# Fusion of pre-norm attention and a mixture of experts: half folds among the normalised tiles, the attention bias added by GpSimd, 6656 columns cast ahead

### Which function is being tuned?

```python
x = x + attention(layernorm(x))      # x: [8, 2048, 1024] float32
x = x + experts(layernorm(x))

def attention(x):
    q = tanh(x @ W_charge.T + b_charge)[..., 0]
    phi_c = mags * q[..., None] ** arange(5)
    shell = x @ W_shell.T + b_shell
    shell = shell / maximum(norm(shell), 1e-12)
    proj = shell @ omega.T + rff_bias
    phi_s = concatenate([cos(proj), sin(proj)]) * rff_scale
    phi = (phi_c[..., :, None] * phi_s[..., None, :]).reshape(b, n, -1) @ W_combine.T
    logits = einsum('bnd,bmd->bnm', phi, phi) * T / temp        # T: decay with distance
    attn = softmax(where(causal, logits, -inf))
    V = x @ W_v.T + b_v
    return einsum('bnm,bmd->bnd', attn, V) @ W_out.T + b_out

def experts(x):                      # 16 experts, the best 2 of each token, hidden width 512
    y = sum over e of gatew[:, e] * ((silu(x @ w1[e].T + b1[e]) * (x @ w3[e].T + b3[e])) @ w2[e].T + b2[e])
    hs = silu(x @ sw1.T + sb1) * (x @ sw3.T + sb3)              # shared, width 1024
    return y + hs @ sw2.T + sb2
```

### What does the change do?

The fold of each of the eight chunks is issued in two halves, between which the norms and projections stand, and the first begins right behind the last transposes. The folded bias is computed on all 128 partitions, among the last two transposed tiles, and copied to SBUF; GpSimd adds it to the 16 tiles of x, and the bias matmuls of the value tiles go. Norms use the banks of the charge and shell products. Two of the four feature products move behind value tiles 0 and 3, and row scores, key scores and maxima stand three tiles later, so that the last row scores and maxima run beside the first attended tiles. The fold weights are loaded from the fifth x piece on. 6656 columns are cast ahead, and 1536 gathered as float32; the cast of expert 12 moves behind the second shared weights. Value tiles 0, 1, 12 and 13 lie elsewhere. The last shared weights are requested one block later, and the two gathers of each token tile at the end are awaited one by one.

```diff
-AHEAD, AHEAD_DMAS = 7168, 4
+AHEAD, AHEAD_DMAS = 6656, 4
...
+    beff_bc = fmB[:, 0:2048].bitcast(F32)
+
     def vpp(kt):
+        if kt < 2:
+            return warena[:, 4096 + kt * 1024: 5120 + kt * 1024]
+        if kt in (12, 13):
+            return fmB[:, (kt - 12) * 1024:(kt - 11) * 1024]
         return fmB[:, kt * 1024:(kt + 1) * 1024] if kt < 12 else warena[:, kt * 1024 - 8192: kt * 1024 - 7168]
...
+    MAX_BESIDE = {7: 0, 8: 1, 12: 2}
+
     def keys_beside(tt):
-        c, r = divmod(tt, 4)
-        return [(c - 1, c * r + i) for i in range(c)]
+        first = [(0, tt - 7)] if 7 <= tt < 11 else []
+        second = [(1, 2 * (tt - 8) + i) for i in range(2)] if 8 <= tt < 12 else []
+        third = [(2, 3 * (tt - 12) + i) for i in range(3)] if tt >= 12 else []
+        return first + second + third
...
-        for t0, t1 in X_PIECES[:-2]:
+        for t0, t1 in X_PIECES[:5]:
             e.wait_ge(landed(f"x{t0}"), 16)
         e.dma_start(out=wo_t.rearrange("p (a b) -> p a b", b=2048),
                     in_=W["woT"].rearrange("p (a b) -> p a b", b=2048)).then_inc(landed("woT"), 16)
         for q in range(4):
+            t0, t1 = X_PIECES[5 + q]
+            if q % 2 == 0:
+                e.wait_ge(landed(f"x{t0}"), 16)
             e.dma_start(out=wv_nat[:, q * 2048:(q + 1) * 2048], in_=W["wv"][:, q * 2048:(q + 1) * 2048]
                         ).then_inc(landed(f"wv{q}"), 16)
-        for t0, t1 in X_PIECES[-2:]:
-            e.wait_ge(landed(f"x{t0}"), 16)
+        e.wait_ge(landed(f"x{X_PIECES[6][0]}"), 16)
+        e.wait_ge(landed(f"x{X_PIECES[8][0]}"), 16)
...
@@ -412,13 +424,18 @@
 
         for x in range(0, 11):
             cast_ahead(x)
+        e.wait_ge(*dve.of("beff1"))
+        for tt in range(NTT):
+            xs = xres[:, tt * D:(tt + 1) * D]
+            e.wait_ge(*dve.of("lnm", 1, tt))
+            e.tensor_tensor(xs, xs, beff_bc, ALU.add).then_inc(*pool.tick("xbias", tt))
         e.wait_ge(*pe.of("pv", 11))
         cast_shared(0)
-        for x in range(11, 13):
+        for x in range(11, 12):
             cast_ahead(x)
         e.wait_ge(*pe.of("pv", NTT - 1))
         cast_shared(1)
-        for x in range(13, NE):
+        for x in range(12, NE):
...
-            if s == NBLK - 3:
-                e.wait_ge(*pe.of("bh", s, 1))
+            if s == NBLK - 2:
+                e.wait_ge(*pe.of("bh", NBLK - 3, 1))
...
-                                                                         axis=0)).then_inc(landed(f"yt{r}"), 16)
+                                                                         axis=0)).then_inc(landed(f"yt{r}_{c}"), 16)
...
 
 
-        e.wait_ge(*pool.of("idbf"))
-        for s in range(20):
-            if s < NTT:
-                if s >= 2:
-                    e.wait_ge(*act.of("lnev", 1, s - 2))
-                ln_transpose(1, s)
-            if s % 4 == 1 and 5 <= s:
-                c = (s - 5) // 4
-                e.wait_ge(*act.of("lnev", 1, 4 * c + 3))
-                if c == 0:
-                    e.wait_ge(*dve.of("ev_sq"))
-                if c >= 2:
-                    e.wait_ge(*act.of("evac", c - 2))
-                group((psA, psB)[c % 2][:, :], [(wsq[:, dc * 128:(dc + 1) * 128], lnT(dc, c * 512, (c + 1) * 512))
-                                                for dc in range(NDC)]).then_inc(*pe.tick("shq", c))
-            if s % 4 == 3 and 7 <= s:
-                c = (s - 7) // 4
-                e.wait_ge(*act.of("sqr", c))
-                if c >= 1:
-                    e.wait_ge(*dve.of("n2m", c - 1))
-                group(psF[0:64, :], [(ones_f[0:64, :], kbuf[c % 2][0:64, :])]).then_inc(*pe.tick("n2", c))
-
+        def shell_charge(c):
+            e.wait_ge(*act.of("lnev", 1, 4 * c + 3))
+            if c == 0:
+                e.wait_ge(*dve.of("ev_sq"))
+            if c >= 2:
+                e.wait_ge(*dve.of("n2m", c - 2))
+            group((psA, psB)[c % 2][:, :], [(wsq[:, dc * 128:(dc + 1) * 128], lnT(dc, c * 512, (c + 1) * 512))
+                                            for dc in range(NDC)]).then_inc(*pe.tick("shq", c))
+
+        def norms(c):
+            e.wait_ge(*act.of("sqr", c))
+            group((psA, psB)[c % 2][0:64, :], [(ones_f[0:64, :], kbuf[c % 2][0:64, :])]).then_inc(*pe.tick("n2", c))
+
+        def bias_rows(half):
+            bank = pair("b", 0)[half]
+            if half == 0:
+                e.wait_ge(landed("woT"), 16)
+                e.wait_ge(landed("bo"), 16)
+                e.wait_ge(*dve.of("ev_small"))
+            at = half * 512
+            group(bank[:, :], [(ones1[0:1, :], bout_row[:, at:at + 512])], final=False)
+            group(bank[:, :], [(bv_col[:, m:m + 1].broadcast_to([128, 128]),
+                                wo_t[:, m * 1024 + at: m * 1024 + at + 512]) for m in range(8)],
+                  first=False).then_inc(*pe.tick("beff", half))
...
-        def fold(dc):
+        def fold(dc, half):
             pc, pd = pair("w", dc)
-            if dc == 0:
-                e.wait_ge(landed("woT"), 16)
-            if dc % 2 == 0:
-                e.wait_ge(landed(f"wv{dc // 2}"), 16)
-            if dc == 1:
-                e.wait_ge(*dve.of("n2m", 3))
-            if dc >= 2:
-                e.wait_ge(*pair_freed("w", dc))
-            group2(pc[:, :], pd[:, :], [wv_nat[:, dc // 2 * 2048 + m * 256 + dc % 2 * 128: dc // 2 * 2048 + m * 256 + dc % 2 * 128 + 128]
-                    for m in range(8)],
-                   [wo_t[:, m * 1024: m * 1024 + 512] for m in range(8)],
-                   [wo_t[:, m * 1024 + 512:(m + 1) * 1024] for m in range(8)]).then_inc(*pe.tick("wvo", dc))
-
+            if half == 0:
+                if dc % 2 == 0:
+                    e.wait_ge(landed(f"wv{dc // 2}"), 16)
+                if dc == 1:
+                    e.wait_ge(*dve.of("beff1"))
+                if dc >= 2:
+                    e.wait_ge(*pair_freed("w", dc))
+            ms = range(half * 4, half * 4 + 4)
+            m = group2(pc[:, :], pd[:, :],
+                       [wv_nat[:, dc // 2 * 2048 + m * 256 + dc % 2 * 128: dc // 2 * 2048 + m * 256 + dc % 2 * 128 + 128]
+                        for m in ms],
+                       [wo_t[:, m * 1024: m * 1024 + 512] for m in ms],
+                       [wo_t[:, m * 1024 + 512:(m + 1) * 1024] for m in ms], first=half == 0, final=half == 1)
+            if half == 1:
+                m.then_inc(*pe.tick("wvo", dc))
+
...
+        shell_charge(3)
+        fold(0, 0)
+        norms(3)
         proj(0)
+        fold(0, 1)
         proj(1)
-        fold(0)
-        fold(1)
+        fold(1, 0)
+        fold(1, 1)
+        fold(2, 0)
+        fold(2, 1)
         proj(2)
-        fold(2)
+        fold(3, 0)
+        fold(3, 1)
+        proj(3)
+        fold(4, 0)
+        fold(4, 1)
         phi(0)
-        fold(3)
-        proj(3)
+        fold(5, 0)
+        fold(5, 1)
+        fold(6, 0)
+        fold(6, 1)
         phi(1)
-        fold(4)
-        fold(5)
-        phi(2)
-        fold(6)
-        fold(7)
-        pc, pd = pair("b", 0)
-        e.wait_ge(*pair_freed("b", 0))
-        e.wait_ge(landed("bo"), 16)
-        group2(pc[0:1, :], pd[0:1, :], [bv_col[:, m:m + 1] for m in range(8)],
-               [wo_t[:, m * 1024: m * 1024 + 512] for m in range(8)],
-               [wo_t[:, m * 1024 + 512:(m + 1) * 1024] for m in range(8)],
-               pre_c=[(ones1[0:1, 0:1], bout_row[:, 0:512])],
-               pre_d=[(ones1[0:1, 0:1], bout_row[:, 512:1024])]).then_inc(*pe.tick("beff"))
-        phi(3)
+        fold(7, 0)
+        fold(7, 1)
...
+            if tt == 3:
                 e.wait_ge(landed("cmask"), 16)
             for dc in range(NDC):
-                e.matmul(pc[:, :], lnT(dc, tt * 128, (tt + 1) * 128), wvo(dc)[:, 0:512], start=dc == 0, stop=False)
-                e.matmul(pd[:, :], lnT(dc, tt * 128, (tt + 1) * 128), wvo(dc)[:, 512:1024], start=dc == 0, stop=False)
+                e.matmul(pc[:, :], lnT(dc, tt * 128, (tt + 1) * 128), wvo(dc)[:, 0:512],
+                         start=dc == 0, stop=dc == NDC - 1)
+                m = e.matmul(pd[:, :], lnT(dc, tt * 128, (tt + 1) * 128), wvo(dc)[:, 512:1024],
+                             start=dc == 0, stop=dc == NDC - 1)
+                if dc == NDC - 1:
+                    m.then_inc(*pe.tick("vp", tt))
...
-            if tt == 0:
-                e.wait_ge(*dve.of("beff1"))
-            e.matmul(pc[:, :], ones1[0:1, :], brow0[0:1, 0:512], start=False, stop=True)
-            e.matmul(pd[:, :], ones1[0:1, :], brow0[0:1, 512:1024], start=False, stop=True).then_inc(*pe.tick("vp", tt))
 
         def gate(tt, bank):
             e.wait_ge(*act.of("lnev", 2, tt))
@@ -743,6 +777,10 @@
 
         for tt in range(12):
             values(tt)
+            if tt == 0:
+                phi(2)
+            if tt == 3:
+                phi(3)
         for r in range(4):
...
+            if tt == 12:
+                e.wait_ge(*pool.of("xbias", NTT - 1))
```

(107 more changed lines are left out.)

### What did one profiled run look like?

How to read it: one execution, slowest core, us unless ns; L and a number is a source line. 1 busy time by engine, 2 the same in 40 slices (tenths; PEclk the granted TensorE clock), 3 DMA queues, 4 the chain that set the end, 5 groups by cost and what they waited for, 6 DMA issues and landing times.

```text
span 856.4 us, 12088 instructions; the slowest of 8 cores (828.0 to 856.4 us)
## 1 busy us (share of the span) xinstructions
PE 736.8 (86%) x4046; PEld 338.7 (40%) x4046; DVE 375.7 (44%) x635; ACT 251.2 (29%) x414; POOL 269.5 (31%) x304
## 2 busy tenths in 40 slices
PE   1568799999889999899889787997998999979983
PEld 0332333334445444444435333443443544433331
DVE  4865734435755467552022211221231332234877
ACT  2567423344352331111322222222332333220000
POOL 0480000000002300022545544454555665304641
PEclk9978999999999999999999999899999999989998
DMA  8999999999987999989939999699569699678997
GB/s 257 266 155 112 111 117 111 109 111 114 150 118 125 137 140 131 112 121 240 215 110 275 245 265 253 148 371 191 140 216 230 201 260 247 173 169 270 301 321 305
DMA packets 54107, 163.64 MB, mean 191 GB/s; under 512 B 19819, under 2 KB 19947, under 8 KB 49440
## 3 DMA queue, kind: packets, MB, share of 16 engines
q0 software_dynamic: 39136, 115.45, 74.8%
q1 hardware_dynamic: 10368, 33.25, 10.8%
q10 hardware_dynamic: 4544, 14.16, 4.6%
HBM read 328.50 MB, written 66.58 MB: 461 GB/s over the span
## 4 chain that ended last, share of the span: by engine, by line
PE 57%; DMA 23%; DVE 8%; issue 6%; ACT 3%; POOL 2%; SPq 0%; another core or an unknown queue 0%; DVEq 0%; ACTq 0%; POOLq 0%
DMA fmA<-w,hbuf 9%; PE psA L542 7%; PE psB L542 6%; PE psH L542 6%; PE psC L554 4%; DMA fmA<-y_dr,hbuf 4%; PE psD L555 4%; PE psG L542 4%; DMA warena<-w,hbuf 3%; PE psD L542 3%; DMA xres<-x_in 3%; PE psF L692 2%; PE psE L561 2%; PE psH L693 2%; DMA fmA<-w13b,hbuf 2%
## 5 line engine op out<-in xcount | busy, mean ns | idle before, releaser
L410 POOL DMA_DIRECT2D warena<-sw x2 | 1.1, 548 | 224.1 <-PE psE L561 224.1
L1056 ACT COPY hbuf<-psF 128x512 bf16<-128x512 bf16 x47 | 27.5, 585 | 148.0 <-PE psF L561 94.8
L554 PE MATMUL psC<-fmA,hbuf 128*128 128x512 bf16 x124 | 51.3, 414 | 18.8 <-DMA fmA<-w,hbuf 18.6
L1043 ACT COPY hbuf<-psE 128x1024 bf16<-128x1024 bf16 x47 | 47.7, 1016 | 29.4 <-PE psE L561 12.8
L502 POOL DMA_INDIRECT fmA<-y_dr,hbuf x32 | 35.8, 1118 | 53.7 <-DVE xres L1490 25.5
L555 PE MATMUL psD<-fmA,hbuf 128*128 128x512 bf16 x124 | 51.6, 416 | 0.0
L435 POOL DMA_INDIRECT warena<-w_bf,hbuf x31 | 30.8, 992 | 65.7 <-PE psH L542 23.0
L561 PE MATMUL psE<-idbf,stage 128*128 128x128 bf16 x304 | 26.7, 239 | 27.3 <-DVE stage L1129 22.0
L1469 DVE COPY pPT<-psC 128x512 f32<-128x512 f32 x16 | 11.1, 692 | 88.0 <-PE psD L555 76.0
L1469 DVE COPY scr<-psC 128x512 f32<-128x512 f32 x15 | 10.4, 692 | 87.6 <-PE psD L555 65.9
L429 POOL DMA_INDIRECT stage<-ln_dr,hbuf x24 | 24.2, 1007 | 75.7 <-DVE hbuf L1443 58.3
(11 more groups left out here) (386 smaller groups left out, 1712.7 us busy)
## 6 DMA issues: line engine op xcount, KB each, us to landing
w_bf<-w13a POOLq DMA_DIRECT2D x64, 448.0 KB, 78.8
y_dr<-hbuf SPq DMA_DIRECT2D x16, 512.0 KB
y_dr<-pPT SPq DMA_DIRECT2D x16, 512.0 KB
out<-xres ACTq DMA_DIRECT2D x16, 512.0 KB, 8.0
y_dr<-scr SPq DMA_DIRECT2D x15, 512.0 KB
warena<-sw POOLq DMA_DIRECT2D x3, 2048.0 KB, 19.4
xres<-x_in SPq DMA_DIRECT2D x4, 1024.0 KB, 24.7
xres<-x_in ACTq DMA_DIRECT2D x3, 1024.0 KB, 19.4
```

Source lines behind the costliest of these rows:

```text
L554: e.matmul(pc, l, rc[i], start=opens, stop=closes)
L1043: e.copy(xT[s % 2], psE).then_inc(*act.tick("xtev", s))
L1056: e.copy(hT[s % 2], psF_b[:, 0:512]).then_inc(*act.tick("hTev", s))
```

### How long did it take before?

| | us |
| --- | --- |
| time, median of 3 runs | 859.68 (855.17 to 875.21) |
| the profiled execution's own time | 857.9 |
| its span on the slowest core (core 5) | 856.4 |
| spans of the eight cores | 828.0 to 856.4 |
| PE busy | 736.8 (86%) |
| DVE busy | 375.7 (44%) |
| GpSimd busy | 269.5 (31%) |
| ACT busy | 251.2 (29%) |
| mean granted clock, die 0 / die 1 | 0.962 / 0.958 |

### Faster or slower?

The edit cost 1.2% of the run time.

The changed kernel took 869.61 us (median of 4 runs, 864.18 to 874.64). Its ratio to the kernel before is 1.0115, with a 95% interval of 1.0066 to 1.0164: it became slower by about 1%. The forecast was 846 us.

What follows compares the result with a forecast made beforehand. PE was taken to set the end before the expert stage. The terms summed to 20 - 2 - 8 + 2 = 12 us, leaning to 14 as not every block waits: 846 us, between 834 and 860.

Steps and rivals of the forecast that it cites:

- The fold in the holes of PE, the clock, and the bias off the path: Before the expert stage: filled PE idle 6 us, higher clock sooner 4, bias row off path 4, bias matmuls gone 6.
- GpSimd's 16 additions are off the path if each takes under 6 us.: In front, GpSimd's 16 additions of the bias to x were to cost nothing if each took under 6 us.
- Larger float32 gathers: Expert stage: 128 KB more per first-layer gather, 0.6 us per block; some 13 blocks at 400 to 600 us give up to 8 us.
- The shorter cast keeps pace with the earlier front: The cast ahead, 2.1 MB less at 107 GB/s, ends some 19 us sooner and so keeps pace with the earlier front.
- Earlier fold weights beside x: In front, the earlier fold weights share the queue with x, which gives back 2 us.
- Splitting the last waits: At the end, splitting the last waits may win 2 us.
- The mechanism of the other side: Gathers saturate DMA through the whole expert stage, 0.6 us on all 47 blocks or 28 us, time 868 us.

### Why was the prediction wrong?

The forecast was 846 us, faster by 14 us; the changed kernel came out slower by 1%, with a ratio of 1.0115 to the kernel before. The main cause of the measured 869.6 us is that GpSimd's sixteen additions hold up the DVE operations whose inputs lie in SBUF. GpSimd adds the bias to x at the very time at which DVE works through the chain that PE waits for. On four of the eight cores a DVE multiplication that takes 0.67 us took 33 to 34 us, until the last addition was done, and PE stood still for about 30 us; on the other four nearly every DVE operation with all inputs in SBUF took 2 to 2.8 us instead of 0.43 to 0.69, and PE waited about 15 us. With the additions alone taken out the kernel took 846.6 us, 1.6% less than the kernel before. With the same additions started later, when DVE reads mostly PSUM, it took 851.6 us, 0.75% less than before. By the medians the additions cost 23 us, of which 18 come back by moving them (by the ratios to the kernel before, 1.0115, 0.9836 and 0.9925, 2.8% and 1.9%).

Point by point:

- **The fold in the holes of PE, the clock, and the bias off the path: 20 us.** Close to the forecast in total, in part by luck, and hidden in the measured time. Without the additions attention ended at 268.4 us in the mean of the cores, against 289.0 before: 20.6 us. It is made of 26.0 us up to the first attended tile, and 5.4 us given back from the first attended tile to the last (98.8 us before, 104.2 in the changed kernel with the additions or without). The prediction had no such term, so its 20 us were met because a gain larger than forecast and a loss that it left out nearly cancel. The later row scores and maxima beside the first attended tiles are the likely reason; this was argued from the order of the program and not run.
- **"GpSimd's 16 additions are off the path if each takes under 6 us."** This is the step that failed. Each took 2.33 us, well under 6, and the condition was the wrong one. It asked whether GpSimd would finish in time, and not what DVE was doing meanwhile. No such addition ran in the kernel before, so no row of its trace could show this. But the rows did show DVE busy for 7.6 of 10 us at 85 to 95 us, right where the additions would stand. The Trainium skill, "SBUF — State Buffer", section "Summary: rules for kernel authors", says that a GpSimd operation that reads SBUF and a DVE operation with two SBUF inputs exclude each other, and adds "Schedule whichever is off the critical path". By that rule the prediction would have had to carry DVE's operations of about 0.7 us at more than 2 us each; the runs show that, and the longer block of 34 us as well.
- **Larger float32 gathers: up to 8 us.** Likely right in kind, and not shown. With 7168 columns put back alone the ratio to the kernel before was 1.0039 instead of 1.0115; with the additions started later it was 0.9895 instead of 0.9925, with 4.3 us less from the last shared tile to the end. That is 3 to 7 us, with intervals that overlap in both pairs. The prediction priced the gathers by PE's waits for second-layer weights, read from one core. In the mean of the cores these waits fell from 17.8 to 11.8 us in the expert stage, and those for the first-layer gathers rose from 12.2 to 16.2.
- **The shorter cast keeps pace with the earlier front.** Right, for the front that was forecast. Without additions the kernel took 846.6 us with 6656 columns and 853.2 us with 7168 (ratios 0.9836 and 0.9908, whose intervals overlap), and with 7168 GpSimd waited 13 to 17 us for the cast on four cores, and PE 5 to 9 us on each core for shared weights that are queued behind the casts. As the front of the changed kernel was not shorter, the smaller cast had nothing to win there.
- **Earlier fold weights beside x, 2 us.** No run separated this.
- **Splitting the last waits, 2 us.** From the first sum of the end to the last addition the cores took 77.5 us before and 74.6 after. But with the request of the last shared weights put back, and the split waits kept, it was 77.7 us, and in the six profiled kernels with the late request, this one among them, it was 74.6 to 76.4 us, whatever else they changed. So the gain goes with the late request, which moved a wait of 3 to 9.5 us ahead of the end stage, and the split itself won nothing that can be seen.
- **The mechanism of the other side.** The prediction named gathers that saturate DMA, with 868 us. The time came out close to that, but by another mechanism: from the last shared tile to the end the changed kernel took 436.9 us against 434.0, not 28 us more.

What stays open is why some cores are blocked through all additions and others take turns. With the additions at this place, each core that took turns had its first addition begin while a DVE multiplication with both inputs in SBUF was running, and each blocked core had it begin with none running, on all 24 cores of three profiled executions. No run tested that as the cause, and it is no general rule: with the additions started later, no first addition met such an operation, and yet 15 of 16 cores took turns.

Open too is a part of the gain in front. Without the additions the part behind the shared layer took 441.6 us, 7.6 us more than before, and so 20.6 us in front became only about 13 us in the time. Up to the first sum of the end it took 365.2 us a core against 356.5. PE's waits for DMA account for 0.5 us of the 8.7 (31.2 against 30.7); 4.3 us are PE busy for longer, at a mean granted clock of 0.951 against 0.962, 2.9 us are booked as issue, and 0.9 us are waits for DVE and ACT. What brought the clock and the issue time about was not found.

### What carries over to other kernels?

Work is not off the path because its engine is idle and its deadline far away. Before elementwise work goes to GpSimd, look at what DVE runs in the same stretch. Here the operations with an input in PSUM passed unharmed, those with all inputs in SBUF were held up (a `tensor_reduce` was not), and one small one was enough to hold up a chain. Put such work where DVE is idle or reads PSUM. Leaving gaps in it, if it has to run beside a chain, may help too; no run here tried it. And a retuned size, like the columns cast ahead here, is right only for the timeline that it was tuned to: by the runs it cost some 3 to 7 us behind the long front, and won about 6 us behind the short one, each time with intervals that overlap.

### What did the runs show of the hardware?

- A DVE `tensor_tensor` of 64x512 that takes 0.67 us alone took 34.35 us beside sixteen GpSimd additions in a row, each of 2.33 us, and ended with the last. On other cores of the same execution DVE got in between the additions, at 2 to 2.8 us for eleven of twelve of its operations with all inputs in SBUF, and GpSimd's additions then took 2.79 us. On the cores of this second kind the first addition began while such a DVE operation was running (63.14 us, inside 62.84 to 63.51), on the others not (64.63 us, after 62.24).
- A `tensor_scalar` of 4 float32 numbers per partition from SBUF, 0.18 us alone, took 15.46 us in the same way. A `tensor_reduce` of the same 4 numbers took 0.16 us beside the additions, and operations with a PSUM input kept 0.68 to 0.76 us.
- The profile counts the blocked time as busy time of DVE, and the chain of waits calls it issue. The sign to look for is a group whose mean is many times that of its like, and more busy time at an equal number of instructions.
- PE's standstill cost more than its own length. The granted clock was 0.50 in 85:105 on core 6, the lower level, and 0.66 in the 10 us behind it. Eight matmuls of 512 columns take 3.45 us at the lower level, as in the kernel without additions and with 7168 columns on core 5, after a wait of 5.0 us (granted clock 0.57 in the 4 us behind it), and 1.73 us at the higher.
